# Linear-attention normalisers computed as rows of one bank and spread to the partitions over DRAM

## The edit

The sum of `kp` goes into `ks32`: eight stationary tiles of 32 columns, of which two are not zero, one for each head of the chunk. The eight normaliser products of a tile are issued together after the first k chunk, into one bank: chunk c writes the partitions 32 (c mod 4) to 32 (c mod 4) + 31, and chunks 4 to 7 are added to chunks 0 to 3. The sixteen heads' normalisers then lie on sixteen rows of the bank. ScalarE takes one logarithm and one exponential of the whole bank; the constant of the logarithm comes from a product of its own, `norm_const`, once. The result is written to DRAM and each row is read back to 64 partitions of the two slots of `rcp`, by two loads for each chunk. `q_norm` waits for these loads and moves to the end of the k stage, between the additions that make the output of the tile before. Tile 0 keeps the old products for its own normalisers. Its first output sub-tile goes chunk by chunk instead of half by half (`o_first`), and GpSimd's scaling of tile 2 now waits for the squares of tile 0. The banks of the q and k chunks rotate over three, since bank 7 is taken by the rows.

```diff
@@ -175,6 +177,11 @@
         h2tok = RKB.rearrange("p (n d) -> p n d", n=2)
         rcp = f32(RKA).rearrange("p (n t) -> p n t", n=2)
+        ks32 = RIM.rearrange("p (c f) -> p c f", c=NCH)
+        rcN = f32(RRW)
         PS = e(nc.psum_tensor("PS", [128, 4096], F32))
         def bank(b):
@@ -397,15 +410,31 @@
                 if c + 3 < NCH:
                     q0(c + 3)
+            def o_first():
+                for c in range(NCH):
+                    if c == 0:
+                        pe.wait_ge(sem["Mev"], 7)
+                    if c == 7:
+                        pe.wait_ge(sem["Mev"], 8)
+                    pe.wait_ge(sem["qn"], c + 1)
+                    for h in range(2):
+                        ins = pe.matmul(bank(h), qn[:, c, 0:128],
+                                        WO[:, c, h * 512:(h + 1) * 512],
+                                        start=(c == 0), stop=(c == NCH - 1))
+                return ins
             def o_b(i, s):
-                if s == 0:
+                if s == 0 and i > 0:
                     pe.wait_ge(sem["qn"], 8 * (i + 1))
-                    if i == 0:
-                        pe.wait_ge(sem["Mev"], 8)
                 if s >= 2:
                     pe.wait_ge(sem["ye"], 4 * i + s - 1)
                 elif i > 0:
                     pe.wait_ge(sem["sg"], 4 * (i - 1) + s + 3)
+                if i == 0 and s == 0:
+                    o_first().then_inc(sem["po"], 1)
+                    return
                 big(pair(s % 2), lambda c: qn[:, c, s * 128:(s + 1) * 128],
                     lambda c, h: WO[:, c, h * 512:(h + 1) * 512]
                     ).then_inc(sem["po"], 1)
@@ -433,41 +462,51 @@
                         pe.wait_ge(sem["qr"], 7 + c)
                     else:
                         pe.wait_ge(sem["nl"], 7)
-                elif c == 1:
-                    pe.wait_ge(sem["kr"], 8 * (i - 1))
                 else:
-                    pe.wait_ge(sem["nl"], 8 * i - 1 + c // 2)
-                q_chunk(i, c, 4 + c % 3)
+                    pe.wait_ge(sem["kr"], 8 * (i - 2) + c + 6)
+                q_chunk(i, c, q_bank(i, c))
             def k_b(i, c):
                 if c == 0:
                     pe.wait_ge(sem["xk"], 8 * (i + 1))
                     if i == 0:
                         pe.wait_ge(sem["wfl"], 64)
-                if i + 1 < NT:
-                    if c < 2:
-                        pe.wait_ge(sem["qr"], 8 * (i + 1) + 6 + 2 * c)
-                    else:
-                        pe.wait_ge(sem["nl"], 8 * (i + 1) + c - 1)
-                elif c >= 3:
+                if c >= 3:
                     pe.wait_ge(sem["kr"], 8 * i + c - 2)
+                elif i + 1 < NT:
+                    pe.wait_ge(sem["qr"], 8 * (i + 1) + c + 6)
                 else:
-                    pe.wait_ge(sem["nl"], 8 * (i + 1))
                     pe.wait_ge(sem["kr"], 8 * i)
-                b = 4 + (2 * c + 2) % 3
                 for kd in range(NCH):
-                    ins = pe.matmul(bank(b), WF[:, kd, c * 128:(c + 1) * 128],
+                    ins = pe.matmul(bank(k_bank(i, c)),
+                                    WF[:, kd, c * 128:(c + 1) * 128],
                                     xk[:, kd, :],
                                     start=(kd == 0), stop=(kd == NCH - 1))
                 ins.then_inc(sem["pkf"], 1)
-            def n_b(i, c):
-                if c == 0:
-                    pe.wait_ge(sem["qr"], 8 * i + 7)
+            def norm_const():
+                pe.wait_ge(sem["nl"], 8)
+                pe.wait_ge(sem["ks32"], 4)
+                for c in range(NCH):
+                    g = 32 * (c % 4)
+                    ins = pe.matmul(bank(7)[g:g + 32, 0:1], ks32[:, c, :],
+                                    ones[:, 0:1], start=(c < 4),
+                                    stop=(c >= 4), skip_group_check=True)
+                ins.then_inc(sem["pcN"], 1)
+            def n_b(i):
+                pe.wait_ge(sem["qr"], 8 * (i + 1))
+                if i == 1:
+                    pe.wait_ge(sem["cN"], 1)
                 else:
-                    pe.wait_ge(sem["kr"], 8 * (i - 1) + c)
-                n_chunk(i, c, 4 + (2 * c + 3) % 3)
+                    pe.wait_ge(sem["nlc"], i - 1)
+                for c in range(NCH):
+                    g = 32 * (c % 4)
+                    ins = pe.matmul(bank(7)[g:g + 32, :], ks32[:, c, :],
+                                    qn[:, c, :], start=(c < 4),
+                                    stop=(c >= 4), skip_group_check=True)
+                ins.then_inc(sem["pnc"], 1)
             def r_b(i, s):
                 if s == 0:
@@ -500,8 +541,8 @@
                         v_b(i - 1, s)
                 for c in range(NCH):
                     k_b(i, c)
-                    if i + 1 < NT:
-                        n_b(i + 1, c)
+                    if c == 0 and i + 1 < NT:
+                        n_b(i + 1)
                 for s in range(NSUB):
                     r_b(i, s)
             for s in range(NSUB):
@@ -660,8 +701,12 @@
                             OP.mult, OP.add).then_inc(sem["cB"], 1)
             def q_norm(i, c):
-                v.wait_ge(sem["rcp"], 8 * i + c + 1)
-                v.wait_ge(sem["pn"], 8 * i + c + 1)
+                if i == 0:
+                    v.wait_ge(sem["rcp"], c + 1)
+                    v.wait_ge(sem["pn"], c + 1)
+                else:
+                    v.wait_ge(sem["rcl%d" % (c % 2)],
+                              32 * (4 * (i - 1) + c // 2 + 1))
                 v.scalar_tensor_tensor(qn[:, c, :], qn[:, c, :], EPS,
                                        rcp[:, c % 2, :], OP.add, OP.mult
                                        ).then_inc(sem["qn"], 1)
@@ -671,6 +716,18 @@
                 v.tensor_copy(WO[:, c, :], pair(c % 2)
                               ).then_inc(sem["Mev"], 1)
                 q_norm(0, c)
+            v.wait_ge(sem["fold"], 24)
+            v.wait_ge(sem["ksbd"], 1)
+            v.memset(ks32[:, :, :], 0.0).then_inc(sem["ksz"], 1)
+            v.wait_ge(sem["ksz"], 1)
+            for k in range(2):
+                for a in range(2):
+                    hs = slice(64 * a, 64 * a + 64)
+                    v.tensor_copy(ks32[hs, 4 * k:4 * k + 4,
+                                       2 * k + a:2 * k + a + 1],
+                                  kcol[hs, 4 * k:4 * k + 4].unsqueeze(2)
+                                  ).then_inc(sem["ks32"], 1)
             def y_out(i, s):
@@ -788,6 +845,10 @@
             for i in range(NT):
                 y_out(i, 0)
+                if i == 0:
+                    v.wait_ge(sem["pcN"], 1)
+                    v.tensor_scalar(cN[:, :], bank(7)[:, 0:1], EPS, EPS,
+                                    OP.mult, OP.add).then_inc(sem["cN"], 1)
                 y_out(i, 1)
                 x2_of(i, 0)
                 y_out(i, 2)
@@ -840,14 +901,25 @@
                     kr_of(i, c)
                     if c > 0:
                         ks_of(i, c - 1)
-                        if i + 1 < NT:
-                            q_norm(i + 1, c - 1)
+                        if i + 1 < NT and c >= 6:
+                            q_norm(i + 1, c - 6)
+                ks_of(i, 7)
                 if i + 1 < NT:
+                    q_norm(i + 1, 2)
+                    q_norm(i + 1, 3)
+                if i > 0:
+                    out_of(i - 1, 0)
+                    out_of(i - 1, 1)
+                if i + 1 < NT:
+                    q_norm(i + 1, 4)
+                    q_norm(i + 1, 5)
+                if i > 0:
+                    out_of(i - 1, 2)
+                if i + 1 < NT:
+                    q_norm(i + 1, 6)
                     q_norm(i + 1, 7)
-                ks_of(i, 7)
                 if i > 0:
-                    for s in range(NSUB):
-                        out_of(i - 1, s)
+                    out_of(i - 1, 3)
             for s in range(NSUB):
                 f_of(NT - 1, s)
                 if s % 2 == 1:
@@ -954,6 +1026,20 @@
                 sc.activation(qn[:, c, :], bank(b), AF.Relu,
                               bias=bqF[:, c:c + 1]).then_inc(sem["qr"], 1)
+            def n_rows(i):
+                sc.wait_ge(sem["pnc"], i)
+                if i == 1:
+                    sc.wait_ge(sem["cN"], 1)
+                    sc.wait_ge(sem["pn"], 8)
+                else:
+                    sc.wait_ge(sem["rcs"], 16 * (i - 1))
+                sc.activation(rcN, bank(7), AF.Ln, bias=cN[:, 0:1]
+                              ).then_inc(sem["nlc"], 1)
+                sc.wait_ge(sem["nlc"], i)
+                sc.activation(rcN, rcN, AF.Exp, scale=-1.0
+                              ).then_inc(sem["rcc"], 1)
             def n_out(i, c, b):
                 n = 8 * i + c
                 sc.wait_ge(sem["pn"], n + 1)
@@ -1063,8 +1149,7 @@
                     rstd_f(i - 1, 0)
                     rstd_f(i - 1, 1)
                 if i + 1 < NT:
```

(43 more changed lines are left out.)

## The program it belongs to

```python
h = layernorm(x)
qp = relu(heads(h, Wq, bq) @ rw) + EPS      # 16 heads x 64 features
kp = relu(heads(h, Wk, bk) @ rw) + EPS
kv = einsum('bhsf,bhsd->bhfd', kp, heads(h, Wv, bv))
norm = einsum('bhsf,bhf->bhs', qp, kp.sum(axis=2))     # one number a head and token
out = einsum('bhsf,bhfd->bhsd', qp, kv) / (norm[..., None] + EPS)
x = x + layernorm(out @ Wo + bo)
h2 = layernorm(x); prev = h2 shifted by one token
xr = mu_r * h2 + (1 - mu_r) * prev;  xk = mu_k * h2 + (1 - mu_k) * prev
x = x + layernorm(sigmoid(xr @ W_r.T) * (relu(xk @ W_k.T) ** 2 @ W_v.T))
```

## The kernel as it stood

| what | value |
|---|---|
| median of 3 runs | 1722.69 us |
| the profiled execution | 1721.11 us, its slowest core's span 1719.6 us |
| spans of the 8 cores | 1711.1 to 1719.6 us |
| mean granted TensorE clock | 0.986 to 0.991 of full speed |
| TensorE busy | 1642.1 us, 95% |
| VectorE busy | 1024.4 us, 60% |
| ScalarE busy | 935.2 us, 54% |
| GpSimd busy | 339.1 us, 20% |
| chain of work that ended last | TensorE 89%, DMA 4%, issue 2%, ScalarE 2%, VectorE 2% |

### Profiler output for the unedited kernel

The page is one execution under the profiler, slowest core; times in us unless marked ns, Lnnn a source line. Parts: engine busy times, 40 slices in busy tenths (PEclk is TensorE's granted clock), DMA queues, the critical chain, the costliest instruction groups (busy, mean ns, idle before and its releaser), DMA issues.

```text
span 1719.6 us, 25392 instructions; the slowest of 8 cores (1711.1 to 1719.6 us)
## 1 busy us (share of the span) xinstructions
PE 1642.1 (95%) x8060; PEld 762.8 (44%) x8060; DVE 1024.4 (60%) x1439; ACT 935.2 (54%) x1620; POOL 339.1 (20%) x220
## 2 busy tenths in 40 slices
PE   2899999999999799999999999999999999999986
PEld 1445444444444244444444444444444444444433
DVE  4644443333324758676586765867768667686683
ACT  3545443322324447566576665765757566675553
POOL 1333343333333300101201112011020120101000
PEclk9999999999999899999999999999999999999998
DMA  9798679679751302423424324243242442423212
GB/s 253 181 272 146 150 142 140 127 112 133 149 63 32 55 7 50 122 56 106 129 50 126 75 82 129 50 129 96 59 130 48 129 119 40 130 44 123 99 25 98
DMA packets 148018, 180.74 MB, mean 105 GB/s; under 512 B 81072, under 2 KB 113840, under 8 KB 147888
## 3 DMA queue, kind: packets, MB, share of 16 engines
q1 hardware_dynamic: 110688, 138.75, 26.4%
q0 software_dynamic: 37200, 40.38, 19.6%
HBM read 168.58 MB, written 33.59 MB: 118 GB/s over the span
## 4 chain that ended last, share of the span: by engine, by line
PE 89%; DMA 4%; issue 2%; ACT 2%; DVE 2%; SPq 0%; DVEq 0%; POOL 0%; ACTq 0%; POOLq 0%
PE PS L237 60%; PE PS L459 13%; PE PS L341 12%; DMA RT<-xt 2%; DMA RX<-x 2%; PE PS L348 2%; PE PS L268 2%; ACT junk L995 1%; ACT junk L981 0%; DVE RV L763 0%; SPq L1204 0%; DVE RV L772 0%; DVE RYF L721 0%; DVE RYF L556 0%; ACT junk L885 0%
## 5 line engine op out<-in xcount | busy, mean ns | idle before, releaser
L459 PE MATMUL PS<-RV,RST 128*128 128x512 bf16 x1024 | 245.5, 384 | 15.8 <-DVE RV L763 15.7
L237 PE MATMUL PS<-RW,RT 128*128 128x512 bf16 x1024 | 238.6, 387 | 10.1 <-DMA RT<-xt 8.5
L556 DVE SCALAR_TENSOR_TENSOR RYF<-PS,rstd,RKB 128x1024 bf16<-128x1024 f32 x64 | 82.2, 1284 | 270.7 <-PE PS L237 266.1
L237 PE MATMUL PS<-RV,RT 128*128 128x512 bf16 x1024 | 231.4, 379 | 1.8 <-DVE RV L530 1.8
L237 PE MATMUL PS<-RWO,RT 128*128 128x512 bf16 x1024 | 225.9, 382 | 3.9 <-DVE RT L665 3.9
L905 ACT ACTIVATE RYF<-PS,rstd 128x1024 bf16<-128x1024 f32 x64 | 71.2, 1113 | 282.9 <-PE PS L237 273.9
L237 PE MATMUL PS<-RWC,RW 128*128 128x512 bf16 x1024 | 223.8, 379 | 0.7 <-DVE RYF L721 0.7
L237 PE MATMUL PS<-RST,RV 128*128 128x512 bf16 x1024 | 223.6, 379 | 0.0
L341 PE MATMUL PS<-RT,RWQ 128*128 128x512 bf16 x960 | 210.8, 379 | 0.0
L690 DVE TENSOR_TENSOR RYF<-PS,boB 128x1024 f32<-128x1024 f32 x64 | 78.4, 1225 | 218.0 <-PE PS L237 218.0
L1118 POOL TENSOR_TENSOR RKA<-RKA,RYF 128x1024 f32<-128x1024 f32 x64 | 141.9, 2217 | 287.9 <-DVE RYF L564 270.4
(11 more groups left out here) (113 smaller groups left out, 1915.0 us busy)
## 6 DMA issues: line engine op xcount, KB each, us to landing
RX<-x SPq DMA_DIRECT2D x128, 512.0 KB, 8.8
out<-RYF SPq DMA_DIRECT2D x64, 512.0 KB, 6.8
RT<-xt POOLq DMA_DIRECT2D x62, 512.0 KB, 10.1
RST<-wkT SPq DMA_DIRECT2D x8, 512.0 KB, 16.0
RST<-wvT SPq DMA_DIRECT2D x8, 512.0 KB, 24.5
RST<-wqT SPq DMA_DIRECT2D x8, 512.0 KB, 27.3
RST<-wo SPq DMA_DIRECT2D x8, 512.0 KB, 17.0
rB<-rsd SPq DMA_DIRECT2D x16, 256.0 KB, 3.4
```

Of the source, the lines that this page charges most:

```text
L237: ins = pe.matmul(p[:, half * 512:(half + 1) * 512], lhs(kd), rhs(kd, half), start=(kd == 0), stop=(kd == NCH - 1))
L459: ins = pe.matmul(bank(b), WF[:, kd, c * 128:(c + 1) * 128], xk[:, kd, :], start=(kd == 0), stop=(kd == NCH - 1))
L556: v.scalar_tensor_tensor(KP[:, u % KPR, :], pair(pair_no("K", u)), rstd[:, u:u + 1], bkB[:, :], OP.mult, OP.add).then_inc(sem["kst"], 1)
```

## Timing with the edit

Run time went up by 4.8%.

The changed kernel takes 1804.63 us (median of 10 runs) against 1722.34 us for the kernel before in the same runs: a ratio of 1.0481, 95% interval 1.0469 to 1.0492. It is slower by 82 us.

A forecast was written before the change was run, and what follows sets the result against it. Outside the first tile TensorE was taken as the bound. From 1722.7 us, 16 (normaliser products) and 11.6 (first tile) go and 7 (way over DRAM) are added: 1702 us, range 1690 to 1717.

The forecast's parts named there:

- The eight normaliser products side by side: K stage of fifteen tiles: eight products in four column groups cost about 0.6 us instead of 1.7, so 16 us go.
- The wait for xk in the first tile: First tile: GpSimd's scaling moves behind the squares, so 7.6 us of TensorE's 11.44 us wait for xk go.
- The start of the output products in the first tile: First tile: taking chunks as they come hides most of one sub-tile, 3.5 us, and some slow start: 4 us go.
- The way over DRAM: A write and four rounds of two-slot loads, done at about 28 us; charged 0.5 us a tile, 7 us.
- The price of a wait: Slow clock of TensorE after each wait: counted only in the 1771 us case, within its 60 us.
- the strongest way to slower: Products don't overlap, rounds take 5 us: 4 to 5 us of wait in fourteen tiles plus slow clock, 60 us; about 1771 us.
- Stores and x loads queue behind it and had room: DMA queue: stores and x loads stand behind the way over DRAM and had room; no cost of their own given.

## Afterwards

### Why the prediction was wrong

The main cause of the slower time is the way of the reciprocals over DRAM through only two slots. With the write and the loads left out, the kernel took 1703.75 us; with four slots in place of two, 1710.6; with two slots of the same narrow type, 1793 and 1802. The changed kernel took 1804.63 and the kernel before 1722.34.

- **The eight normaliser products side by side, forecast 16 us: right.** The k products with the normalisers fell from 15.54 to 14.47 us a tile, and by 16.8 us over all. Eight k chunks alone are 13.81 us (64 products, as in the stages without normalisers), so the eight normaliser products cost 0.66 us, where they cost 1.73: 2.6 times less. The Trainium skill, in TensorE: Matmul & The Clock Gate, section "Measured speedup vs the span model", gives 2.38 times for three column tiles of 32 columns. This trace, with four column groups, each used twice, agrees in kind.
- **The wait for xk in the first tile, forecast 7.6 us: right.** TensorE's first k product waits there for xk, which VectorE makes in sixteen half-chunks. The second eight fell from 10.86 to 3.26 us once GpSimd's scaling stood elsewhere, and TensorE's wait from 11.44 to 3.85.
- **The start of the output products in the first tile, forecast 4 us: the sign was wrong.** The forecast counted what TensorE would hide and not what VectorE had been given in the same place, four copies into the 32-column tiles. They began together with GpSimd's scaling of tile 1, and took 8.32 us for 0.78 us of work; TensorE waited 5.6 us for them. From the last normalised chunk to the end of the first tile's output products it took 21.4 us, against 17.0 before, and so the stretch from that chunk to the first k product gave 3.1 us (42.97 to 39.83) and not 11.6. With four slots and the scaling held back until the copies were made, the output products ended after 14.4 us, 2.6 us sooner than before where 4 were forecast, and the stretch took 33.99 us. It is the same collision that the forecast had read for xk, and overlooked one step on. The Trainium skill, in SBUF — State Buffer, section "SBUF: two separate sides", says that VectorE and GpSimd share a pair of ports: of a GpSimd operation and a VectorE operation in a two-port mode, or with two inputs in SBUF, the one that starts first holds the pair for its whole instruction, and the other waits. The copies' mean of 2.06 us beside GpSimd operations of 2.13 us agrees.
- **The way over DRAM, forecast 7 us: this is the step that failed.** VectorE multiplies the eight chunks of a tile by their reciprocals, two chunks a round, as two slots allow. The forecast had the last chunk done about 28 us into the k stage, "just when TensorE asks for them", and charged 0.5 us a tile. Measured, in medians of fifteen tiles: the first multiplication starts at 14.8 us (forecast 14), a round of one slot takes 5.0 us (forecast 4.1), and the last multiplication starts at 32.1 and ends at 32.8, with TensorE asking at 28.3. Three rounds alone make 2.7 us of the difference. A round is more than a landing (3.0 us) and a multiplication (0.7): it has two loads, each of which takes the queue 0.57 us to issue, and in the mean 4.0 us pass from the issue of the first to the landing of both; taking up the landed pair and asking for the next add 0.3. With the output additions moved behind the multiplications a round took 4.5 us, nearly all of the gain in the landing (3.6 us), not in VectorE. The output stage began 4.6 us late a tile, 69 us in fifteen; 66.5 of them show as TensorE's wait for the last normalised chunk.
- **The price of a wait was left out of the expected case.** After each wait TensorE ran at the lower of its two clocks for 3 to 6 us, and the output products took 2.2 us longer a tile, 32.8 us in all. The forecast named the slow clock only in the case that it gave as the strongest way to slower: rounds of 5 us and 4 to 5 us of wait in fourteen tiles, 1771 us. The mechanism of the long rounds is the one that came; its other half, products that don't overlap, did not. Its 60 us were too few by its own terms: fourteen waits of 4 to 5 us are 56 to 70 us before any slow clock, and 102 us came. So it ended 34 us short even with the products' gain left out of it.
- **"Stores and x loads queue behind it and had room": only just.** The stores stand behind the reciprocals' loads in the same queue. A tile's first store goes out 14.2 us after its first gate product, and 4.7 us after it where the way over DRAM is left out. In the changed kernel VectorE waits 90.2 us for stores, where the kernel before had no such wait, and TensorE 2.0 us through it. With all chunks multiplied before the output additions, the first store went out about 3 us later (17.5 us after the first gate product), the kernel took 1869.17 us, and TensorE waited 77.7 us there.
- **The slow write was a false suspect.** It takes 6.6 us beside the load of the transposed x and 2.0 without, but with it made fast the kernel took 1809.63 us. VectorE reaches the first multiplication only at 14.0 us in any case, also with no DRAM at all, and the load that was moved made the reciprocals' first loads slower (up to 8.6 us).

What stays open: the 7 us between four slots (1710.6) and no way over DRAM (1703.75). With four slots TensorE still waits 3.0 us in all behind stores and 1.7 us for the last normalised chunk, and without the way over DRAM for neither; output stages up to 1.8 us longer show in a few tiles. No run takes these apart. Open too is why a pair of loads lands after 4.0 us in the changed kernel and after 3.6 us with the additions moved.

### What to carry to other kernels

Price a way over DRAM as a loop: rounds times (issue of the first load to the landing of the last, hand-over, use), with the number of slots as the divisor, and lay the end of the last round against the time at which the bottleneck asks. When that sum ends within a microsecond or two of the deadline, charge a miss in every tile, with the slow clock behind it, or add slots first; bf16 slots in the same space turned 4.8% slower into 0.7% faster, though the same bf16 with two slots gained under 1%. And when small work is put on VectorE, look at what GpSimd is released by at the same moment.

### What the runs showed of the hardware

- Eight products of 128x32 by 128x512, in four column groups of one bank, cost 0.66 us in the place of eight of 128x128 that cost 1.73.
- A DRAM write of 256 KB landed after 2.0 us when no load of the transposed x went beside it, and after 6.6 us (median, up to 8.5) when one did. The Trainium skill, in DMA: Bandwidth & Descriptors, section "Anatomy of one DMA — SWDGE (gpsimd) path", puts a transfer that GpSimd issues at about 2.0 us plus its bytes at 436 GB/s, which for 256 KB is 2.6 us (an estimate); the quiet write, issued by SyncE, took 2.0.
- Loads of 128 KB and of 64 KB, with 64 rows each, landed after 3.0 and 2.7 us: halving the bytes saved 0.3 us.
- VectorE copies of 64x4 elements took 2.06 us each beside GpSimd's multiplications and 0.2 us without.
- After waits of 2.4 to 5.9 us (mean 4.4) TensorE was granted the lower of its two clocks for 3 to 6 us, and the output products took 2.2 us longer in the mean of fifteen tiles.
